# Reordering the routing of the last token group in a fused token-mixer and expert kernel

**Trace summary.** One profiled execution on the slowest core, in us unless ns is written; L12 is line 12 of the kernel. 1 busy time (PEld: TensorE's weight loads), 2 busy tenths in 40 slices (PEclk: granted clock), 3 DMA queues, 4 the chain that ended last, 5 costly groups with the idle time before them and its releaser, 6 DMA issues.

```text
span 298.6 us, 5862 instructions
## 1 busy us (share of the span) xinstructions
PE 275.7 (92%) x1638; PEld 233.9 (78%) x1639; DVE 212.1 (71%) x602; ACT 169.6 (57%) x352; POOL 162.5 (54%) x204
## 2 busy tenths in 40 slices
PE   5799999889998999998999999999999899999991
PEld 1488888677666777767998989898789799999980
DVE  7689999967996667632467799976888945545540
ACT  1364779998778748478615946323353434544530
POOL 8326999999999722185471451507036533334332
PEclk9999999999999999999999999999999999999998
DMA  4293000000000002102326170224035523222110
GB/s 121 39 241 119 2 1 1 0 2 0 0 2 0 1 3 65 42 10 97 105 70 197 31 237 3 106 58 145 0 88 156 160 68 81 69 69 55 48 53 0
DMA packets 18299, 19.02 MB, mean 64 GB/s; under 512 B 5658, under 2 KB 15383, under 8 KB 18210
## 3 DMA queue, kind: packets, MB, share of 16 engines
q1 hardware_dynamic: 16338, 13.96, 17.6%
q0 software_dynamic: 1936, 4.76, 4.3%
HBM read 13.75 MB, written 6.04 MB: 66 GB/s over the span
## 4 chain that ended last, share of the span: by engine, by line
PE 47%; DVE 11%; ACT 4%; issue 2%; POOL 1%; ACTq 0%; DVEq 0%
PE ps L1611 40%; PE ps L1971 3%; DVE hidT L1557 1%; PE ps L1750 1%; DVE e L1462 1%; DVE xB L1368 1%; ACT xB L913 1%; PE ps L1859 1%; DVE e1r L1457 1%; DVE base L1420 1%; PE ps L1860 1%; ACT hidT L1097 1%; PE ps L1661 1%; DVE begins L1432 0%; ACT e1r L999 0%
## 5 line engine op out<-in xcount | busy, mean ns | idle before, releaser
L1207 DVE SCALAR_TENSOR_TENSOR acc<-ps,convw,acc 128x511 f32<-128x511 f32 (+2 forms) x60 | 44.3, 747 | 4.1 <-ACT acc L854 2.6
L1611 PE MATMUL ps<-e1r,rT 128*128 (+1 forms) x190 | 37.5, 343 | 1.8 <-DVE rT L1451 1.8
L1611 PE MATMUL ps<-e,hidT 128*128 x228 | 37.0, 311 | 0.2 <-issue 0.2
L1611 PEld LDWEIGHTS ps<-e1r,rT 128*128 128x128 f32 (+1 forms) x190 | 30.3, 189 | 6.7 <-issue 2.2
L707 POOL DMA_INDIRECT sorted_rows<-xB,posi x16 | 18.4, 1149 | 30.8 <-DVE posi L1402 26.8
L1611 PEld LDWEIGHTS ps<-e,hidT 128*128 128x128 f32 x228 | 32.9, 189 | 1.3 <-issue 1.0
L1611 PE MATMUL ps<-m,xch 128*128 128x196 f32 x192 | 33.2, 330 | 0.0
L1611 PEld LDWEIGHTS ps<-m,xch 128*128 128x128 f32 x192 | 31.7, 190 | 0.1
L782 POOL DMA_INDIRECT out_h<-acc,ids x19 | 18.9, 997 | 22.8 <-DVE acc L1571 22.0
L1611 PE MATMUL ps<-rT,m1r 128*128 128x512 f32 x120 | 29.9, 402 | 0.0
L1026 ACT CAST rT<-ps 128x128 fp32r<-128x128 f32 x19 | 5.0, 265 | 43.0 <-PE ps L1860 43.0
(11 more groups left out here) (266 smaller groups left out, 654.3 us busy)
## 6 DMA issues: line engine op xcount, KB each, us to landing
BCz<-in_L_ffn_W SPq DMA_DIRECT2D x4, 576.0 KB, 6.4
acc<-sorted_rows SPq DMA_DIRECT2D x19, 98.0 KB, 2.1
acc<-sorted_rows SPq DMA_DIRECT2D x19, 96.0 KB, 2.0
stg<-in_L_ffn_W SPq DMA_DIRECT2D x4, 384.0 KB, 3.4
stg<-in_L_ffn_W SPq DMA_DIRECT2D x8, 192.0 KB, 4.1
sorted_rows<-sorted_rows SPq DMA_DIRECT2D x4, 194.0 KB, 3.4
m<-in_L_attn_mlp_W SPq DMA_DIRECT2D x1, 576.0 KB, 6.3
stg<-in_L_attn_mlp_W SPq DMA_DIRECT2D x1, 384.0 KB, 4.6
```

The source lines that it names most:

```text
L1207: ins = V.scalar_tensor_tensor(acc[:, n % 4, d:S], ps[:, n % 3, 0:S - d], convw[:, n % NCT, k:k + 1], acc[:, n % 4, d:S], ALU.mult, ALU.add)
L1611: return T.matmul(o, l, r, start=start, stop=stop)
```

**Starting point.**

| | before |
|---|---|
| median of 3 runs | 300.48 us (300.35 to 300.56) |
| profiled execution | 300.35 us, span 298.6 us |
| PE busy | 275.7 us (92%) |
| DVE busy | 212.1 us (71%) |
| ACT busy | 169.6 us (57%) |
| POOL busy | 162.5 us (54%) |
| granted TensorE clock, mean | 0.996 |

**Computes.**

```python
h = h + _L0_attn_ref(_layernorm(h), ...)   # ends in gelu(h @ mlp_W1) @ mlp_W2
# expert layer, x = layernorm(h):
gate_logits = jnp.einsum('bte,en->btn', x, Wg) + bg
top = jnp.argmax(gate_logits, axis=-1)
h1 = gelu(jnp.einsum('bte,neh->nbth', x, W1) + b1)
y = jnp.einsum('nbth,nhe->nbte', h1, W2) + b2
out = h + y[expert == top]
```

**Patch.** On VectorE, `second_norm` and `choose` of group 3 go ahead of slot 0, `first_slots` of wave 1 goes from before the slots' first `lo_rows` into slot 0 together with `slot_table(1)`, and the later steps move one or two slots earlier. TensorE's counts of group 3 move from slot 2 to slot 0. GpSimd does each `scatter(q)` one `pow_second` later, and the last one after slot 1. `mlp_down` waits once for all six GELUs of its group, where it waited for each chunk by itself. SyncE loads a slot's residual rows always before the later slot's rows, and copies the four pads one slot earlier in part.

```diff
-        PAD_STEPS = {4: (0, 1), 5: (2, 3)}
+        PAD_STEPS = {3: (0,), 4: (1, 2), 5: (3,)}
...
             for j in range(2, FIRST[2] - 1):
+                load_h1(j, j % 2)
                 if j + AHEAD in FIRST:
-                    load_h1(j, j % 2)
                     stage_ready(FIRST.index(j + AHEAD))
-                    load_x2(j + AHEAD, (j + AHEAD) % 2)
-                else:
-                    load_x2(j + AHEAD, (j + AHEAD) % 2)
-                    load_h1(j, j % 2)
+                load_x2(j + AHEAD, (j + AHEAD) % 2)
...
             for q in range(TB):
                 pow_second(q)
-                if q < TB - 1:
-                    scatter(q)
+                if q:
+                    scatter(q - 1)
...
-                if j == 2:
+                if j == 1:
                     scatter(TB - 1)
...
+            lo_rows(2, 0)
+            second_norm(TB - 1)
+            hidden_lo(0, 0)
+            choose(TB - 1)
             slot_limits(1)
-            first_slots()
-            lo_rows(2, 0)
-            hidden_lo(0, 0)
-            slot_table(1)
             for j in range(PEELED):
                 lo_rows(j + 3, (j + 1) % 2)
-                if j == 0:
-                    second_norm(TB - 1)
                 hidden_lo(j + 1, (j + 1) % 2)
                 add_h1(j, j // 2, j % 2, j < 2)
-                if j == 1:
-                    choose(TB - 1)
-                elif j == 2:
+                if j == 0:
                     read_ranks(TB - 1)
+                    first_slots()
+                    slot_table(1)
+                elif j == 1:
                     place(TB - 1)
                     pad_starts()
-                elif j == 3:
+                elif j == 2:
                     slot_limits(2)
                     first_slots()
-                elif j == 4:
+                elif j == 3:
                     slot_table(2)
...
             def mlp_down(q):
+                pe.wait_ge(s["gelu_done"], (q + 1) * HT)
...
                     for c in range(HT):
-                        if t == 0:
-                            pe.wait_ge(s["gelu_done"], q * HT + c + 1)
...
-                if j == 3:
+                if j == 1:
                     pe.wait_ge(s["ranks_read"], TB)
...
-                if j == 2:
-                    pe.wait_ge(s["xT_split"], AHEAD + j + 1)
+                if j == 0:
+                    pe.wait_ge(s["xT_split"], AHEAD + 1)
                     ranks(TB - 1)
```

**Forecast.** From 160 us on TensorE was taken as the limit nearly everywhere. Costs of 0.8 + 0.4 + 1.8 us, less 0.2 us, gave 2.8 us more: 303.3 us, range 301.2 to 304.9 us, slower at 0.83.

**Effect.** Run time went up by 1.0%.

| | before | after |
|---|---|---|
| median | 300.42 us (4 runs) | 303.47 us (303.18 to 304.06, 4 runs) |
| ratio | | 1.0105, 95% interval 1.0082 to 1.0129 |
| profiled execution | 300.35 us, span 298.6 us | 303.57 us, span 301.8 us |
| mean granted clock | 0.996 | 0.992 |

What follows compares the result with a forecast made beforehand.

Steps and rivals of the forecast that it cites:

- the three named costs: Predicted losses: mlp_down's single GELU wait 0.8 us, late second scatter 0.4 us, first_slots moved into slot 0 1.8 us.
- The GELU wait, 0.8 us: Last MLP group: mlp_down's first product would wait from 195.29 us until the sixth GELU ended at 196.09 us.
- The late rows of slot 0, 0.4 us behind the GELU wait: Second scatter after the power: rows near 200.6 us, wanted at 200.15 us with the GELU cost in; about 0.4 us lost.
- The two added: Ahead of slot 0: the 0.8 us GELU loss and the 0.4 us late-rows loss, both entered in the predicted sum.
- The transpose that no longer waits, 0.2 us given back: TensorE: 0.2 us subtracted from the predicted costs for a transpose that no longer waits.
- The slot reordering, 1.8 us: Slot 0: first_slots before slot_table(1) and lo_rows(4) starts up(4) 1.9 us later; up(8) comes about 1.8 us later.
- the old waits: TensorE's waits for VectorE's low halves of slot rows: 1.8 us in two, the longest 1.3 us ahead of slot 8's product.
- The strongest way to not slower: VectorE overlaps idle time, slot 0's table is free, only the GELU wait stays: 299.6 us; faster 0.11, within 0.2% 0.06.

**Why the prediction was right in its sum and wrong in its terms.**

The main cause of the 3.05 us is the late second scatter, which delays the first rows that the experts work on: TensorE stood 1.68 us ahead of its first transpose of slot rows, and that transpose came 2.8 us later than before, counted from the start of the last MLP group. With the late scatters and the GELU wait both undone, and only the order in the slots changed, the kernel took 300.58 us; with the late scatters in again 303.48 us on the same chip, 2.9 us more. With only the first two scatters late it took 303.41 us on another chip, by the ratios to the kernel before (1.0102 and 1.0027) 2.3 us more, and TensorE stood 2.3 us ahead of that transpose. The changed kernel takes 303.47 us. Behind this cause a second one is hidden: with the scatters alone put back, the GELU wait counts, and only 1.1 us came back, to 302.35 us.

- *The prediction as a whole*: 303.3 us, slower, in a range of 301.2 to 304.9 us. The time, 303.47 us, lies in it, and the direction was right for reasons that the traces bear out: each of the three named costs is there when it is looked for alone. But the sum came out through errors that cancel, the rows 1.6 us too early and the slots 1.2 us too dear, so that a miss of only 0.2 us is luck.
- *The GELU wait, 0.8 us*: seen at its place, since the last group's down products began 0.87 us later, counted from the group's start. But it is worth nothing beside late scatters. With it undone alone the kernel took 303.48 us against 303.47 us, as the rows come when they come and TensorE only waits longer for them (2.36 us in place of 1.68 us). With the scatters in their old place it costs more than was said: 302.35 us with it and 300.58 us without, 1.8 us, of which the traces show 0.97 us up to slot 0's product, and in the profiled execution about 1.1 us from slot 4's product to slot 5's, at a granted clock of 0.66 (from 222 to 227 us). The other three executions of this kernel, with only the scatters put back, at mean clocks of 0.997 and 0.998, took 301.87 to 302.52 us against 302.95 us of the profiled one; the middle one is still 1.6 us above 300.58 us, so that about 0.6 us stays unexplained.
- *The late rows of slot 0, 0.4 us behind the GELU wait*: this is the step that failed most. The mechanism was right and the size off. The prediction let the rows be there 4 us after the last scatter was issued: 2 us to land and 2 us for the load. Measured were 1.8 us from the end of the last issue (195.4 us) to the landing (197.2 us), then 1.0 us in which SyncE reads the address and issues the load, then 3.2 us until TensorE goes on: 6.0 us. In the three other traces with the second scatter late the way was 5.2 to 5.7 us. The transpose came 2.8 us late, counted from the group's start, where the prediction had 1.2 us with the GELU wait in it.
- *The two added*: costs in front of the same event don't add; the later one counts. The prediction counted the rows only beyond the GELU wait, so that its 1.2 us for both is sound as a sum. But by its own figures the rows alone, at 200.6 us, set all of it, and the 0.8 us that it named the GELU wait's did not come back when that wait was undone.
- *The transpose that no longer waits, 0.2 us given back*: seen, and a little larger. The second transpose of slot rows came 2.4 us later than before, where the first had been 2.8 us late.
- *The slot reordering, 1.8 us*: too large. The reordering alone takes 300.58 us against 300.02 us of the kernel before on the same chip, 0.56 us (0.8 us by the ratio of 1.0027). VectorE laid end to end gave lo_rows(4) and up(4) 1.9 us late; measured was 1.1 us in the trace of the reordering alone, counted from the last MLP group's start. What was right is that it doesn't win the old waits back: the 1.3 us ahead of slot 8 went, and 1.6 us came ahead of slot 4's product, since first_slots and slot_table(1), together about 4.7 us in the changed kernel (217.95 to 222.63 us), now stand in one slot of 4.36 us.
- *Not foreseen*: GpSimd's bias additions, pushed by the late third scatter beside VectorE's choose, stretched its last step from 0.75 to 1.57 us. The third scatter late alone, on top of the reordering, gave 301.54 us with the kernel before at 300.43 us, a ratio of 1.0031 against 1.0027 without: a real mechanism, worth 0.1 us by the ratios, 0.8 us in the traces and about 1 us by the medians, which are of two chips.
- *The strongest way to not slower*, that VectorE's steps fit the idle time and the slots win: it didn't come. Its time, 300.48 less 1.8 plus 0.8 us, is 299.5 us and not 299.6 us. Even with the scatters and the GELU wait undone the kernel was not faster than before (interval 1.0009 to 1.0044).

Ahead of slot 3's product the changed kernel also shows 0.54 us of "issue". TensorE now waits for lo_rows(3) in the block that counts the ranks, and reads the expert's number only after it; before, the number was read while TensorE waited. The wait of 0.5 us is in all six traces with the new order of the slots and in neither of the two with the old one. That the reading of the number is what it consists of is argued from the order of the program and was not tried alone.

**What to carry to other kernels.**

When a DMA is moved a little later, follow it to the engine that needs its data, with the whole way in the count: the issues of all its parts, the landing, the reading of the address by the next queue, the load, and the first use. Here the last of the four issues ended 4.3 us before TensorE was ready for the rows, which looked harmless, and the way from there was 6.0 us. Add costs only where they end in different waits; of those in front of one event, count the last. And when table or routing steps are moved between loop steps, look at the largest load of one step, not at the sum: a wait that leaves slot 8 can come back at slot 4.

**What the runs showed of the hardware.**

- The granted clock of TensorE fell behind single waits in some executions and not in others: to 0.50, the 1.2 GHz level, behind a wait of 2.36 us (a tile of the down product took 3.40 us, not 2.16 us), and to 0.72 over 6 us behind waits of 0.90 and 0.54 us; but it stayed at 1.00, the 2.4 GHz level, right behind 2.29 us at the same place with only the first two scatters late, and behind 1.68 us in the changed kernel. So a wait can cost more than its length: with only the scatters late, four executions spread from 302.74 us (mean clock 0.994) to 305.30 us (0.983).
- VectorE's small operations on SBUF were slowed two to two and a half times beside GpSimd's additions (G 0.75 to 1.57 us, begins 0.63 to 1.56 us). Beside GpSimd's indirect DMA issues most of the small steps kept near 0.16 to 0.31 us each, but not all: in the old order of the slots with late scatters a doff step took 0.65 us in place of 0.15 us.
- A load whose address lies in a table took 1.0 us from the landing of what it waited for to its issue, in all four traces with the second scatter late, and 2.3 to 3.2 us from there to TensorE's first use.
